# Even bins for the context's short spectrum, a new order in phase two, and work moved off VectorE

## The diff under test

The context's short spectrum is no longer computed by matmuls. The long (128-point) transform of the 64 context rows has the short one's bins at its even positions; these are gathered from `vhat` by six strided DMAs. `vhat` has four slots and a separate pair for the swapped copy. `long_spectra` runs one tile ahead. TensorE does the correlation first, then `turn_weights`; the low part of an FFN product slips into the next iteration. The second norm is applied by ScalarE with a shift that GpSimd computes. VectorE replaces the eight largest exponentials by zero, and GpSimd subtracts to keep them.

```diff
 def gather_khat(m, q):                                   # SyncE
+    sp.wait_ge(vhat_copied, m * 2 + 2)
+    wait(sp, crossed, m)
+    for row in range(2):
+        low_half, high_half = slice(row, L, 2), slice(L + row, P, 2)
+        sp.dma_start(khat[row:P:2, 0], vhat[row:P:2, q, row]).then_inc(khat_in, 16)
+        sp.dma_start(khat[high_half, 1], vhat[low_half, q, row]).then_inc(khat_in, 16)
+        sp.dma_start(khat[low_half, 1], vhat[high_half, q, row]).then_inc(khat_in, 16)
 # TensorE
-                three(ps_k, [w[:, 0] for w in dfts], [w[:, p] for w in cs], True, True).then_inc(qk_done, 1)
+                if b:
+                    correlation()
                 if c:
                     turn_weights()
...
                 if a:
                     spectra(m, p)
-                if b:
-                    correlation()
...
-                if d and b:
+                if d and not (isinstance(m, int) and m == 3):
+                    ffn_h_low()
+                if d:
...
                     turn_x2()
                 if c:
                     weight_spectra()
...
-                if a:
-                    long_spectra(m, p)
+                if a and not (isinstance(m, int) and m + 1 >= NT):
+                    long_spectra(m + 1, 1 - p)
 # VectorE
-                    nc.vector.tensor_scalar(x2[:], x2[:], mv[:, 0:1], rstd[:, 1:2],
-                                            ALU.subtract, ALU.mult).then_inc(x2_ready, 1)
-                    steps.did(nc.vector.scalar_tensor_tensor(flat[0], flat[0], CUT, flat[1], ALU.is_le, ALU.mult))
+                        steps.did(nc.vector.match_replace(out=picked[:, g], in_to_replace=exp8[:, g],
+                                                          in_values=shifted[:, g], imm_value=0.0))
-                if c:
-                    split_weights()
...
                 if b:
                     delay_peaks()
+                if c:
+                    split_weights()
+                if b:
+                    delay_shifts()
                 if d and b:
                     split_x2()
-                if b:
-                    delay_shifts()
 # ScalarE
+                    act.wait_ge(rstd2_step, (m - 2) * RSTD2_STEPS)
+                    nc.scalar.activation(x2[:], x2[:], ACT.Identity, bias=shift2[:], scale=rstd[:, 1:2]).then_inc(x2_ready, 1)
-                nc.scalar.copy(khat[:, 0], ps_k).then_inc(khat_copied, 1)
 # GpSimd, iteration2 after the change, in its order
+                    nc.gpsimd.tensor_tensor(minus_mean[:], mv[:, 0:1], minus_one[:], ALU.mult).then_inc(rstd2_step, 1)
+                    nc.gpsimd.tensor_tensor(shift2[:], rstd[:, 1:2], minus_mean[:], ALU.mult).then_inc(rstd2_step, 1)
+                        keep_h(m - 4)
+                    nc.gpsimd.tensor_tensor(row_of(x1_all, m - 3), x2[:], bias[:], ALU.add).then_inc(biased, 1)
+                    split_x1(m + 1, 1 - p)
+                    split_context(m + 2, p)
                     pool.wait_ge(delay_step, m * DELAY_STEPS)
+                    nc.gpsimd.tensor_tensor(flat[0], flat[1], flat[0], ALU.subtract).then_inc(kept_exps, 1)
+                    pool.wait_ge(kept_exps, m)
                     nc.gpsimd.tensor_tensor(wgt[:], picked[:], rden[:].unsqueeze(2).to_broadcast([P, TOPN, L]),
                                             ALU.mult).then_inc(wgt_ready, 1)
-                if d and b:
-                    keep_h(m - 3)
```

More of the change, by code:

```diff
@@ L172, in build @@
         ic = sb("ic", [P, 2, P])
-        io = sb("io", [P, 2, L])
+        io = sb("io", [P, 4, L])
         khat = sb("khat", [P, 2, D])
         cross = sb("cross", [P, 2, 2, D])
-        vhat = sb("vhat", [P, 2, 2, 2, D])
+        vhat = sb("vhat", [P, PLAIN + 2, 2, D])
         wf_raw = sb("wf_raw", [P, KD, D])
-        wfs = [sb(f"wfs{h}", [P, KD, D], F32R) for h in "hl"]
+        wfs_high = sb("wfsh", [P, KD, D], F32R)
         wa_raw = sb("wa_raw", [P, KD, R])
@@ L275, in build @@
         wb_lo = sem("wb_lo")
[L276 to L280, removed]
+        x1s_hi = sem("x1s_hi")
+        x1s_lo = sem("x1s_lo")
+        cs_hi = sem("cs_hi")
+        cs_lo = sem("cs_lo")
+        q_done = sem("q_done")
+        khat_in = sem("khat_in")
         vhat_swapped = [sem("vhat_swapped0"), sem("vhat_swapped1")]
@@ L385, in phase2 @@
             for m in range(2, FILL2):
[L386 to L391, removed]
+                iteration(m, m % PLAIN, True, True, True, m >= 3)
+            with eng.Fori(FILL2 // PLAIN, NT // PLAIN - 1) as i:
+                for q in range(1, PLAIN + 1):
+                    iteration(i * PLAIN + q, q % PLAIN, True, True, True, True)
+            for m in range(NT - PLAIN + 1, NT):
+                iteration(m, m % PLAIN, True, True, True, True)
             iteration(NT, 0, False, True, True, True)
             iteration(NT + 1, 1, False, False, True, True)
-            iteration(NT + 2, 0, False, False, False, True)
+            iteration(NT + 2, 2, False, False, False, True)
         LAST1 = (NT, 0, False, True, False), (NT, 0, False, False, True), (NT + 1, 1, False, False, True)
@@ L480, in _, with gather_khat, swap_vhat, serve @@
             load_residual(NT - 2)
[L483 to L489, removed]
-                sp.wait_ge(vhat_copied, m * 2 + 2)
[L491 to L499, removed]
+            def gather_khat(m, q):
+                sp.wait_ge(vhat_copied, m * 2 + 2)
+                wait(sp, crossed, m)
[4 more added lines that the diff above has]
+                    sp.dma_start(khat[low_half, 1], vhat[high_half, q, row]).then_inc(khat_in, 16)
+            def swap_vhat(m, q):
+                p = q % 2
+                wait(sp, spec_ready, m * 2 - 2)
+                sp.dma_start(vhat[L:P, PLAIN + p], vhat[0:L, q]).then_inc(vhat_swapped[p], 16)
+                sp.dma_start(vhat[0:L, PLAIN + p], vhat[L:P, q]).then_inc(vhat_swapped[p], 16)
+            def serve(m, q):
+                gather_khat(m, q)
+                if not isinstance(m, int) or m + 3 < NT:
+                    load_context(m + 3, (q + 1) % 2)
+                swap_vhat(m, q)
             sp.wait_ge(up_done, NG * NT)
@@ L519, in _ @@
             for m in range(2, FILL2):
[L520 to L525, removed]
+                serve(m, m % PLAIN)
+            with sp.Fori(FILL2 // PLAIN, NT // PLAIN - 1) as i:
+                for q in range(1, PLAIN + 1):
+                    serve(i * PLAIN + q, q % PLAIN)
+            for m in range(NT - PLAIN + 1, NT):
+                serve(m, m % PLAIN)
             with sp.Fori(0, NT // BATCH) as i:
@@ L651, in spectra @@
             def spectra(m, p):
-                pe.wait_ge(xc_hi, m * 2 + 2)
-                pe.wait_ge(xc_lo, m * 2 + 2)
+                pe.wait_ge(x1s_hi, m + 1)
+                pe.wait_ge(x1s_lo, m + 1)
                 wait(pe, crossed, m)
-                wait(pe, vhat_copied, m * 2 - 1)
-                three(ps_q, [w[:, 0] for w in dfts], [w[:, p] for w in x1s], True, True)
-                three(ps_k, [w[:, 0] for w in dfts], [w[:, p] for w in cs], True, True).then_inc(qk_done, 1)
+                three(ps_q, [w[:, 0] for w in dfts], [w[:, p] for w in x1s], True, True).then_inc(q_done, 1)
             def long_spectra(m, p):
[L662 to L666, removed]
+                pe.wait_ge(cs_hi, m + 1)
+                pe.wait_ge(cs_lo, m + 1)
+                wait(pe, vhat_copied, m * 2)
+                if not isinstance(m, int) or m >= 3:
+                    pe.wait_ge(spec_ready, m * 2 - 5)
                 three_rows(ps_v, [w[:, 1] for w in dfts], [w[:, p] for w in cs], v_done)
@@ L692, in base, with iteration2 @@
                 nc.tensor.matmul(ps_last[g], lhsT=ident[:], rhs=x1_all[:, g], start=True, stop=False)
-            def iteration2(m, p, a, b, c, d, beside=None):
+            def iteration2(m, q, a, b, c, d, beside=None):
+                p = q % 2
                 def turn_weights():
@@ L709, in weight_spectra @@
                     pe.wait_ge(wt_lo, m - 1)
[L710 to L713, removed]
+                    pe.wait_ge(vhat_copied, upto(m * 2 + 2, 2 * NT))
                     three_rows(ps_w, [w[:, 2] for w in dfts], wts, w_done)
@@ L1091, in weight_product @@
                 def weight_product(row):
+                    slot_, swapped = (q + 2) % PLAIN, PLAIN + p
+                    both = vhat[:, slot_:swapped + 1:swapped - slot_]
                     dve.wait_ge(w_done, m * 2 - 3 + row)
@@ L1119, in delay_picks @@
                     steps.did(nc.vector.reciprocal(rden[:], den[:]))
[L1121 to L1125, removed]
-                    steps.did(nc.vector.scalar_tensor_tensor(flat[0], flat[0], CUT, flat[1], ALU.is_le, ALU.mult))
+                    wait_apart(dve, exp_done, m * 2)
+                    for g in range(TOPN):
+                        steps.did(nc.vector.match_replace(out=picked[:, g], in_to_replace=exp8[:, g],
```

(107 more changed lines are left out.)

80 lines of the change are left out of this document (42 added, 38 removed).

## What the kernel has to compute

```python
x = layernorm(x + gated_mlp(x))            # keeps the 50% largest |silu| of 1376
# cross attention by delays, per batch and channel, over the 64 positions:
corr = ifft(fft(q) * conj(fft(k))).real    # q = x, k = v = ctx, length 64
w, idx = top_k(corr, 8); w = softmax(w)
out = sum_i w[i] * v[minimum(idx[i] + pos, 63)]
x = layernorm(x + out)
# ffn: H = x @ W.T + b, a rank-32 path z = x @ A mixed by 8 experts on every second row
x = layernorm(x + H + delta)
```

## Where the time went without the edit

| | |
|---|---|
| median of 3 runs | 672.66 us (671.93 to 672.77) |
| profiled execution, its span | 671.48 us, 669.7 us |
| busy over the span | TensorE 617.0, VectorE 513.3, ScalarE 299.8, GpSimd 176.4 us |
| 470 to 520 us (50 us): TensorE, VectorE, ScalarE, GpSimd busy | 47.43, 44.34, 23.17, 27.73 us |
| 520 to 570 us (50 us), the same | 47.44, 44.42, 22.80, 26.80 us |
| transition, 396 to 408 us (12 us): TensorE, VectorE | 5.62, 11.79 us |
| start of one short-spectrum matmul to the next | 501.20 to 501.43 us on the timeline |
| four low-part FFN matmuls, L761 | 1.14 us |

### Profiler output for the unedited kernel

One profiled execution on the slowest core, in us unless ns is written; L12 is line 12 of the kernel. 1 busy time (PEld: TensorE's weight loads), 2 busy tenths in 40 slices (PEclk: granted clock), 3 DMA queues, 4 the chain that ended last, 5 costly groups with the idle time before them and its releaser, 6 DMA issues.

```text
span 669.7 us, 10592 instructions
## 1 busy us (share of the span) xinstructions
PE 617.0 (92%) x3136; PEld 481.9 (72%) x3136; DVE 513.3 (77%) x1414; ACT 299.8 (45%) x505; POOL 176.4 (26%) x215
## 2 busy tenths in 40 slices
PE   5969999999999999999999995899999999997785
PEld 5758888888888888888888874567667667764552
DVE  5788677768767767867776879688998998998476
ACT  5742643553453363364355363444444444432126
POOL 0333101010010010010101023556455455534405
PEclk9989999999999999999999997899999999999889
DMA  9600000001000000110100043433233233220006
GB/s 361 214 0 17 32 1 32 32 1 31 31 0 31 31 2 30 31 31 0 31 31 2 17 143 105 100 95 95 65 94 92 65 87 85 63 62 20 1 0 251
DMA packets 20335, 40.40 MB, mean 60 GB/s; under 512 B 3952, under 2 KB 4848, under 8 KB 20304
## 3 DMA queue, kind: packets, MB, share of 16 engines
q1 hardware_dynamic: 20304, 40.04, 19.8%
HBM read 23.25 MB, written 4.19 MB: 41 GB/s over the span
## 4 chain that ended last, share of the span: by engine, by line
PE 60%; DVE 24%; issue 8%; POOL 4%; ACT 2%; DVEq 1%; DMA 1%; POOLq 0%; ACTq 0%; SPq 0%
PE ps L421 17%; PE ps L423 17%; PE ps L422 17%; DVE spec L1096 4%; PE ps L593 3%; DVE picked L1114 3%; DVE top L1103 2%; DVE tstat L1286 1%; PE ps L722 1%; PE ps L552 1%; DVE shifted L1109 1%; POOL rstd L1532 1%; DVE cross L1089 1%; POOL wgt L1597 1%; DVE x L1067 1%
## 5 line engine op out<-in xcount | busy, mean ns | idle before, releaser
L1358 ACT ACTIVATE side<-mag,search 128x1376 int8<-128x1376 f32 x64 | 92.5, 1445 | 18.6 <-DVE search L887 13.8
L1350 ACT ACTIVATE s<-ps 128x1376 f32<-128x1376 f32 x16 | 21.1, 1321 | 149.0 <-PE ps L423 146.0
L421 PE MATMUL ps<-wdh,sth 128*128 128x512 f32 (+1 forms) x176 | 72.4, 411 | 0.0
L423 PE MATMUL ps<-wdh,stl 128*128 128x512 f32 (+1 forms) x176 | 70.3, 399 | 0.0
L422 PE MATMUL ps<-wdl,sth 128*128 128x512 f32 (+1 forms) x176 | 69.8, 396 | 0.0
L421 PE MATMUL ps<-wuh,xsh 128*128 128x512 f32 (+1 forms) x168 | 64.6, 385 | 0.0
L423 PE MATMUL ps<-wgh,xsl 128*128 128x512 f32 (+1 forms) x168 | 62.1, 370 | 0.0
L422 PE MATMUL ps<-wgl,xsh 128*128 128x512 f32 (+1 forms) x168 | 62.1, 370 | 0.0
L423 PE MATMUL ps<-wuh,xsl 128*128 128x512 f32 (+1 forms) x168 | 62.1, 370 | 0.0
L422 PE MATMUL ps<-wul,xsh 128*128 128x512 f32 (+1 forms) x168 | 62.1, 369 | 0.0
L421 PE MATMUL ps<-wgh,xsh 128*128 128x512 f32 (+1 forms) x168 | 62.1, 369 | 0.0
(11 more groups left out here) (228 smaller groups left out, 1583.2 us busy)
## 6 DMA issues: line engine op xcount, KB each, us to landing
vhat<-vhat SPq DMA_DIRECT2D x32, 256.0 KB, 3.6
x_all<-xT_dram SPq DMA_DIRECT2D x16, 256.0 KB, 2.8
x_all<-x_dram SPq DMA_DIRECT2D x16, 256.0 KB, 2.7
cx<-ctx_in_dram SPq DMA_DIRECT2D x16, 256.0 KB, 2.8
khat<-khat SPq DMA_DIRECT2D x32, 128.0 KB, 2.3
out_dram<-tout SPq DMA_DIRECT2D x16, 256.0 KB, 2.0
x_all<-w_gateT_dram SPq DMA_DIRECT2D x4, 688.0 KB, 6.2
x_all<-w_upT_dram SPq DMA_DIRECT2D x4, 688.0 KB, 6.3
```

Source lines behind the costliest of these rows:

```text
L421: nc.tensor.matmul(out_ap, lhsT=a[0], rhs=b[0], start=start, stop=False)
L423: return nc.tensor.matmul(out_ap, lhsT=a[1], rhs=b[0], start=False, stop=stop)
L1350: nc.scalar.activation(s[:, p], ps_gate[:, 0:I], ACT.Silu).then_inc(silu_done, 1)
L1358: nc.scalar.activation(side[:], mag[:, p], ACT.Sign, bias=thr[:], scale=-1.0, accum_out=balance[:]).then_inc(balanced, 1)
```

## Forecast, written ahead of the run

GpSimd's 12.7 us loop was taken to bind phase two. Some 12 steady iterations gain 1.5 us, the first two save 1.4 us, the last three give back about 1.5 us: 671.2 us forecast, range 662 to 679.

## On the chip

The kernel now needs 1.0% more time.

The changed kernel took 679.42 us (median of 4 runs, 679.06 to 679.45), against 672.29 us before (4 runs, 671.86 to 672.77): a ratio of 1.0105, interval 1.0087 to 1.0122. It is 7.1 us slower. The profiled execution has a span of 677.4 us, 7.7 us over the 669.7 us of before.

What follows compares the result with a forecast made beforehand.

Steps and rivals of the forecast that it cites:

- the first two iterations of phase two: Beside phase one's end, these iterations were to save the short spectra, 1.4 us together.
- a steady iteration gains only 0.1 to 0.2 us: Each steady period of phase two, taken as 12.85 us before, was to shorten by this little.
- a new loop over GpSimd: In phase two, from one GpSimd weight product to the next through ScalarE's copy: 12.7 us, binding the period.
- ScalarE's copy of h: In GpSimd's loop, the FFN product's copy was to end 4.9 us after wgt, two handshakes included.
- the gain of 1.5 us over the phase: Steady savings of 0.1 to 0.2 us each, taken over some 12 iterations of phase two.
- The selection's loop: In phase two, from weights through correlation and VectorE's selection to the next weights: to fall to about 12.4 us.
- The end: In the last three iterations the norm's longer path over GpSimd and ScalarE was to give back about 1.5 us.
- The correlation moved to the front: In the selection's loop, the correlation was to start right after wgt, not 2.0 us later, saving about 1.9 us.
- the masked multiply that left and the split of the weights that came in: On VectorE in the selection's loop: 0.69 us was to leave and about as much to come in.
- The gather: The gather's DMAs were to have most of an iteration, since vhat is a tile ahead.
- The way to slower that was named: GpSimd's passes or the late copy stretch its loop by 0.4 us to 13.1 us, giving about 677 us; slower overall 0.35.

## Afterwards

### Why the prediction was wrong

Forecast was 671.2 us, slightly faster; measured were 679.42 us, 1.05% slower and just outside the range of 662 to 679 us.

**What made it slower, the main cause.** The start of phase two cost 5.2 of the 7.7 us that the profiled span grew by, and 4.4 of these hang on GpSimd's queue: it waited for a cast that ScalarE now makes later, and a one-time pass then stood in the way of the weights. The prediction booked the first two iterations of phase two as a gain of 1.4 us, because two short spectra fewer are computed there, and set nothing for the next one. That is the step that failed. The time to the norm of tile 15 did not fall at all (425.99 to 426.23 us), and the stretch from there to the weights of tile 2 grew from 22.19 to 27.37 us. ScalarE casts x1 behind its exponentials in the changed kernel; GpSimd idled 4.09 us for it and then ran the one-time 4.53 us split of the FFN weights ahead of the selection's subtraction, while VectorE's picks had been ready for 3.5 us. That is 3.9 of the 5.2 us; the other 1.3 us came in the next period, whose correlation took 3.41 us behind 3.69 us of idle TensorE, at a granted clock of 0.65 on average. With ScalarE's casts put ahead of the exponentials the stretch fell to 22.99 us; with the same edit made where the subtraction stood on VectorE it fell from 26.83 to 22.18 us. The kernel as a whole then gained only 1.15 us (678.27 us). It lost 1.9 us ahead of the stretch, where the same edit set GpSimd's splits beside two VectorE passes, which then took 2.20 and 1.49 us and not 1.59 and 0.54; and it lost 1.6 us in the tail, where 32 matmuls took 5.63 us and not 3.95. Counted from the start of the span, the weights of tile 2 begin at 448.18 us before the change, at 453.60 us after it and at 451.12 us with the casts first: 2.5 of 5.4 us came back. With the 4.53 us split put behind the weights, and the casts left late, the stretch was still 26.28 us (678.54 us in all), because the next tile's norm then queued behind it on GpSimd. The prediction counted work per steady iteration and did not walk GpSimd's queue through the one iteration that holds the split.

**Why nothing made up for it.** The prediction said that a steady iteration gains only 0.1 to 0.2 us, because a new loop over GpSimd takes 12.7 us. Measured: a period of 12.80 us against 12.77 us, in the middle of the phase. The form of the loop was right, with the terms as foreseen: ScalarE's copy of h ended 4.93 us after wgt had, where 4.9 us had been set down. But the gain was counted from 12.85 us, and that is the longer of two values between which the periods of before alternate (12.70 and 12.85 us); all 13 average 12.67 us. So the gain of 1.5 us over the phase was in truth a loss of 1.0 us. GpSimd's subtraction, 1.28 us, stands in this loop and in the selection's; with it on VectorE, where it takes 0.69 us, the period fell to 12.16 us and the kernel to 671.0 us, 8.4 us less. That one pass cost more than the whole slowdown.

**The selection's loop was mis-sized.** This loop goes from the weights over TensorE's correlation and VectorE's selection to the next weights. It was set at 12.4 us, so GpSimd's loop was said to bind alone. It takes 12.8 us. With GpSimd's adds of h moved behind the weights, GpSimd stood idle 1.09 us before the subtraction, and the period was still 12.80 us (681.39 us in all). The term left out is a wait inside VectorE's part: 0.69 us for ScalarE's cast of the turned x2. It comes late because ScalarE now applies the norm itself, in 0.82 us where VectorE took 0.55 us, after the cast of the turned weights, and then copies h before that cast. That the placement of the norm is what makes it late is read from the trace; no run moved it.

The Trainium skill, "ScalarE: Activation LUTs", section What ACT_TABLE_LOAD costs, gives an activation with a bias per partition 280 ns plus 0.833 ns per element, and 93 ns for each further operand per partition; an estimate from it is 0.80 us for 512 elements with scale and bias. The trace agrees, with 0.82 us.

**The end.** Forecast was 1.5 us given back in the last three iterations, since the norm's path got longer. From the last weights to the tail it took 0.78 us more, about half of that; the tail took 0.51 us more, and the tail differs by up to 2.2 us between kernels for another reason, told below. No run tested whether the norm's path made the 0.78 us.

**The correlation moved to the front.** The prediction took about 1.9 us off the selection's loop for this, and that was right: the correlation starts 0.14 us after the weights and not 2.02 us. From VectorE's first peak to the next weights, though, it took 9.40 us and not 7.65: GpSimd's subtraction with its handshake is 1.35 us of that, VectorE's wait 0.69 us, and the masked multiply that left and the split of the weights that came in nearly cancel. TensorE now stands idle 1.29 us ahead of each correlation.

**The gather.** Its DMAs were said to have most of an iteration. From 430 to 620 us no engine's wait in the changed kernel is put down to a DMA, so that step held.

**The way to slower that was named.** The prediction gave 677 us for a GpSimd loop stretched to 13.1 us. The time came near that, but not in this way: the loop takes 12.80 us, and the loss is in the fill.

### What to carry to other kernels

When work moves to an engine with idle time, walk every loop through that engine's queue, with its slower pass: a pass that takes 0.69 us on VectorE and 1.28 us on GpSimd costs 0.6 us per period if it stands between the selection and the next tile, however idle GpSimd is. Look for one-time work in the fill that hides in a wait of the steady order; reordering a neighbouring engine can take the wait away and leave the work in the path. Starting an engine's passes earlier is not free either, if they then run beside another engine's. And when two loops come out within some tenths of a microsecond, treat them as tied until one has been shortened alone.

### What the runs showed of the hardware that was not expected

VectorE's pass that applies the MLP norm of tile 14 (128x512, one input tile in SBUF) took 0.54 us in the five kernels where GpSimd does nothing beside it, and 1.49 or 1.50 us in the three where a split of 128x512 runs on GpSimd when it starts: the kernel before, and the two with ScalarE's casts first. In the two with the casts first, a VectorE pass over 128x1376 just ahead took 2.20 us and not 1.59, and a GpSimd split 2.62 us and not about 1.3. In these rows the passes read as taking turns: with the casts first, each of the three ended 1.45, 1.13 and 0.29 us behind the pass of the other engine that it overlapped. So a pass can cost up to 1.3 us more than alone by what stands beside it.

The tail is nearly the same code in all kernels, yet it took 38.5 to 40.7 us. The windows of the first 20 us of the tail, in the changed kernel and then with ScalarE's casts first, show the granted clock as the third number from the end:

```profile
638.40:648.40 10.00, 6.61 (x16) 5.05 (x17) 7.72 (x34) 0.62 (x2) 1.69 (x1) 0.50 0.01 2
648.40:658.40 10.00, 9.48 (x48) 6.08 (x46) 7.61 (x17) 2.72 (x5) 0.00 (x0) 0.99 0.00 1
```

```profile
636.00:646.00 10.00, 6.61 (x19) 4.57 (x19) 7.73 (x34) 0.62 (x2) 1.69 (x1) 0.66 0.00 0
646.00:656.00 10.00, 8.19 (x39) 7.23 (x39) 6.10 (x13) 2.75 (x5) 0.00 (x0) 0.71 0.00 1
```

In the first ten microseconds TensorE has 16 or 19 short matmuls between waits for VectorE. The changed kernel had its clock back at 2.4 GHz (0.99) for the mix and took 3.95 us for the 32 matmuls of it; with ScalarE's casts first the clock averaged 0.71, they took 5.63 us, and the tail was 1.6 us longer. The kernel with the FFN weights' split behind the weights and the subtraction on VectorE shows 0.66 and 0.70, and the longest tail, 40.7 us. The first number does not tell which of the two comes: the kernel before had 0.66 and then 1.00, and the shortest tail, 38.5 us. What decides it is open. So up to 2 us of a total can hang on the clock of one late stretch, and differences of about 1 us between kernels of this study are not to be explained by the edit alone.
